# Block-diagonal keys by a masked product on GpSimd instead of DMA transfers, in a two-layer transformer kernel

## What was changed

One product on GpSimd now writes each block-diagonal tile: the keys, read four times, times a mask `hm` of 128 x 4 that is one where the partition belongs to head j of its group of 32 partitions. The tiles become four heads wide (`kbd1` 128 x 1024 where it was 128 x 4096, `kbdc` 128 x 960 where it was 128 x 3840), and each group of 32 partitions holds its own four heads. A matmul of the scores contracts over the 32 rows of one group: four of 256 columns for the windows where there were two of 512, and one of 480 columns as before for the cross attention. The order of the window scores is by groups of four heads with both sequences, and `d1`, `m1`, `p1T` follow it. The two products stand in GpSimd's order after the third normalisation and ahead of the first `swiglu`. The 32 transfers of each pair and the two memsets go; DVE makes the mask by one reduction of the identity at the start.

```diff
@@ sync @@
-            def spread(dst, src, moved):
-                for h in range(NH):
-                    sp.dma_start(dst[D * h:D * h + D, :, h, :], src[D * h:D * h + D, :, :]).then_inc(moved, 16)
-            def window_keys(w):
-                sp.wait_ge(k1T_ok, after(w, 1))
-                sp.wait_ge(pe_S1, after(w - 1, 4))
-                spread(kbd1, k1T, kbd1_in)
-            def cross_keys(w):
-                sp.wait_ge(kcT_ok, after(w, 1))
-                sp.wait_ge(pe_Sc, after(w - 1, 8))
-                spread(kbdc, kcT, kbdc_in)
@@ gpsimd @@
-                g.memset(kbdc[:, :, :, :], 0.0).then_inc(zero_ok, 1)
+            def blocks(dst, src, n):
+                return g.tensor_tensor(dst[:, :, :, :].rearrange("p j b t -> p j (b t)"),
+                                       src[:, :, :].rearrange("p b t -> p (b t)")[:, None, :].to_broadcast([C, 4, n]),
+                                       hm[:, :, None].to_broadcast([C, 4, n]), ALU.mult)
+            def window_blocks(w):
+                pool.wait_ge(hm_ok, 1)
+                pool.wait_ge(k1T_ok, after(w, 1))
+                pool.wait_ge(pe_S1, after(w - 1, 4))
+                blocks(kbd1, k1T, TP).then_inc(kbd1_ok, 1)
+            def cross_blocks(w):
+                pool.wait_ge(kcT_ok, after(w, 1))
+                pool.wait_ge(pe_Sc, after(w - 1, 8))
+                blocks(kbdc, kcT, 2 * LC).then_inc(kbdc_ok, 1)
...
                     normalise(mv3_ok, ln3_ok, z3_ok, x3, mv3, ln3, z3, EPS1, i3)
+                if 1 in live:
+                    window_blocks(i1)
+                    cross_blocks(i1)
+                if 3 in live:
                     swiglu(i3, 0)
@@ vector @@
+            v.tensor_reduce(hm[:, :], ident[:, :].rearrange("p (g j d) -> p j g d", j=4, d=D), AX.XY, ALU.add) \
+                .then_inc(hm_ok, 1)
...
-                v.memset(kbd1[:, :, :, :], 0.0).then_inc(zero_ok, 1)
@@ tensor, window_scores(w, t) @@
-                for h in range(2):
-                    n = S1_BANK[t]
-                    r = mm(ps[64 * h:64 * h + 64, 512 * n:512 * n + 512], q1T[:, b, WIN * h:WIN * h + WIN],
-                           kbd1[:, b, 8 * q:8 * q + 8, WIN * h:WIN * h + WIN])
+                g = slice(32 * t, 32 * t + 32)
+                for b in range(2):
+                    o = 512 * S1_BANK[t] + 256 * b
+                    for h in range(2):
+                        w_ = slice(WIN * h, WIN * h + WIN)
+                        r = mm(ps[64 * h:64 * h + 64, o:o + 256], q1T[g, b, w_], kbd1[g, :, b, w_])
@@ tensor, cross_scores(w, t) @@
-                mm(bank(SC_BANK[t], L, 0, 4 * LC), qcT[:, b, :], kbdc[:, b, 4 * c:4 * c + 4, :]
-                   .rearrange("p h k -> p (h k)")).then_inc(pe_Sc, 1)
+                g = slice(32 * c, 32 * c + 32)
+                mm(bank(SC_BANK[t], L, 0, 4 * LC), qcT[g, b, :], kbdc[g, :, b, :]).then_inc(pe_Sc, 1)
```

More of the change, by code:

```diff
@@ L119, in pixart_layers_kernel @@
         k1T = sb("k1T", C, 2, L)
-        kbd1 = sb("kbd1", C, 2, NH, L)
+        kbd1 = sb("kbd1", C, 4, 2, L)
         vbd1 = sb("vbd1", 128, 2 * 2 * NG, 2, 32)
-        m1 = sb("m1", L, 2, NH)
-        d1 = sb("d1", L, 2, NH, WIN)
+        m1 = sb("m1", L, NG, 2, 4)
+        d1 = sb("d1", L, NG, 2, 4, WIN)
         ones1 = sb("ones1", 128, 2, 32)
@@ L126, in pixart_layers_kernel @@
         x1w = sb("x1w", L, 2, C)
-        p1T = sb("p1T", 128, 2, NH // 2, L)
+        p1T = sb("p1T", 128, NG, 4, L)
         o1T = sb("o1T", C, 2, L)
@@ L134, in pixart_layers_kernel @@
         qcT = sb("qcT", C, 2, L)
-        kbdc = sb("kbdc", C, 2, NH, LC)
+        kbdc = sb("kbdc", C, 4, 2, LC)
+        hm = sb("hm", C, 4)
         S = sb("S", L, 2, NH, LC)
@@ L188, in pixart_layers_kernel @@
         x4_out, = sems("x4_out")
-        kbd1_in, kbdc_in = sems("kbd1_in kbdc_in")
+        kbd1_ok, kbdc_ok, hm_ok = sems("kbd1_ok kbdc_ok hm_ok")
         pe_z0, pe_q0, pe_v0, pe_S0, pe_P0T, pe_ev, pe_rl = sems("pe_z0 pe_q0 pe_v0 pe_S0 pe_P0T pe_ev pe_rl")
@@ L275, in pixart_layers_kernel @@
         N_MODS = NE * 2 + 2 + 12
-        N_ZERO = 8
+        N_ZERO = 6
         N_ROW_LOADS, N_SMALL, N_BIG = 13, 8, 5
@@ L384, in body @@
                     values_to_B(i2)
-                if 1 in live:
-                    window_keys(i1)
                 if 2 in live:
                     x_to_M(i2)
-                if 1 in live:
-                    cross_keys(i1)
                 if 3 in live:
@@ L487, in norm_top @@
                                 rc[:, h:h + 4, None].to_broadcast([L, 4, LC]), ALU.mult).then_inc(P_ok, 1)
+            def blocks(dst, src, n):
[6 more added lines that the diff above has]
+                pool.wait_ge(pe_S1, after(w - 1, 4))
+                pool.sem_inc(passed, 1)
+                blocks(kbd1, k1T, TP).then_inc(kbd1_ok, 1)
+            def cross_blocks(w):
+                pool.wait_ge(kcT_ok, after(w, 1))
+                pool.wait_ge(pe_Sc, after(w - 1, 8))
+                pool.sem_inc(passed, 1)
+                blocks(kbdc, kcT, 2 * LC).then_inc(kbdc_ok, 1)
             def columns(dst, copied, a, b, pair):
@@ L567, in _ @@
             r.then_inc(zero_ok, 1)
+            dve.wait_ge(id_ok, 1)
+            v.tensor_reduce(hm[:, :], ident[:, :].rearrange("p (g j d) -> p j g d", j=4, d=D), AX.XY, ALU.add) \
+                .then_inc(hm_ok, 1)
             dve.wait_ge(su_pe, 1)
@@ L710, in window_shift @@
             def window_shift(w, t):
-                b, q = t // 2, t % 2
-                sc = bank(S1_BANK[t]).rearrange("p (h k) -> p h k", k=WIN)
+                sc = bank(S1_BANK[t]).rearrange("p (x k) -> p x k", k=WIN)
+                m = m1[:, t, :, :].rearrange("p b h -> p (b h)")
                 dve.wait_ge(pe_S1, after(w, 4, t + 1))
-                v.tensor_reduce(m1[:, b, 8 * q:8 * q + 8], sc, AX.X, ALU.max).then_inc(m1_ok, 1)
+                v.tensor_reduce(m, sc, AX.X, ALU.max).then_inc(m1_ok, 1)
                 dve.wait_ge(m1_ok, after(w, 4, t + 1))
-                v.tensor_tensor(d1[:, b, 8 * q:8 * q + 8, :], sc, m1[:, b, 8 * q:8 * q + 8, None]
-                                .to_broadcast([L, 8, WIN]), ALU.subtract).then_inc(d1_ok, 1)
+                v.tensor_tensor(d1[:, t, :, :, :].rearrange("p b h k -> p (b h) k"), sc,
+                                m[:, :, None].to_broadcast([L, 8, WIN]), ALU.subtract).then_inc(d1_ok, 1)
             def window_norm(w):
@@ L912, in p1T_copy @@
             def p1T_copy(w, t):
-                b, q = t // 2, t % 2
                 act.wait_ge(pe_p1T, after(w, 4, t + 1))
-                a.copy(p1T[:, b, 4 * q:4 * q + 4, :], bank(P1T_BANK[t]).rearrange("p (k t) -> p k t", t=L)) \
-                    .then_inc(p1T_ok, 1)
+                a.copy(p1T[:, t, :, :], bank(P1T_BANK[t]).rearrange("p (k t) -> p k t", t=L)).then_inc(p1T_ok, 1)
             def z_copy(i, b):
@@ L942, in window_keys @@
                 act.wait_ge(pe_qk1, after(w, 1))
-                act.wait_ge(kbd1_in, after(w - 1, 16 * NH))
+                act.wait_ge(kbd1_ok, after(w - 1, 1))
                 a.activation(k1T[:, :, :], two(bank(1, C, TP, 2 * TP)), ACT.Identity, bias=col("b_qkv", 1)) \
@@ L954, in cross_keys @@
                 act.wait_ge(pe_ckv, after(w, 1))
-                act.wait_ge(kbdc_in, after(w - 1, 16 * NH))
+                act.wait_ge(kbdc_ok, after(w - 1, 1))
                 a.activation(kcT[:, :, :], two(bank(3, C, 0, 2 * LC)), ACT.Identity, bias=col("b_kv", 0)) \
@@ L1032, in window_exp @@
             def window_exp(w, t):
-                b, q = t // 2, t % 2
                 act.wait_ge(d1_ok, after(w, 4, t + 1))
-                a.activation(d1[:, b, 8 * q:8 * q + 8, :], d1[:, b, 8 * q:8 * q + 8, :], ACT.Exp, scale=SC1) \
-                    .then_inc(E1_ok, 1)
+                a.activation(d1[:, t, :, :, :], d1[:, t, :, :, :], ACT.Exp, scale=SC1).then_inc(E1_ok, 1)
             def queries_copy(w):
@@ L1301, in window_scores @@
                 pe.wait_ge(q1T_ok, after(w, 1))
-                pe.wait_ge(kbd1_in, after(w, 16 * NH))
-                b, q = t // 2, t % 2
+                pe.wait_ge(kbd1_ok, after(w, 1))
                 if t == 0:
@@ L1325, in window_T @@
                 pe.wait_ge(E1_ok, after(w, 4, t + 1))
[L1326 to L1329, removed]
+                for b in range(2):
+                    for q in range(2):
+                        n = 2 * b + q
+                        r = back_to(bank(P1T_BANK[t], 128, L * n, L * n + L),
+                                    d1[:, t, b, 2 * q:2 * q + 2, :].rearrange("p h k -> p (h k)"))
                 r.then_inc(pe_p1T, 1)
@@ L1343, in window_values @@
                                     r = mm(ps[32 * gq:32 * gq + 32, o:o + WIN], lhsT,
-                                           p1T[:, b, 2 * gq + q, WIN * h:WIN * h + WIN], q == 0, q == 1)
+                                           p1T[:, gq, 2 * b + q, WIN * h:WIN * h + WIN], q == 0, q == 1)
                 r.then_inc(pe_o1, 1)
```

(6 more changed lines are left out.)

## What the kernel has to compute

```python
# self attention in windows of 64 tokens
qkv = jnp.roll(h @ w_qkv + b_qkv, -SHIFT, axis=1).reshape(B, 2, 64, 3, 16, 8)
scores = jnp.einsum('bnqhd,bnkhd->bnhqk', q, k) / sqrt(8)
attn = softmax(scores)
# cross attention with the 16 largest scores of each row
scores = jnp.einsum('bqhd,bkhd->bhqk', q, k) / sqrt(8)      # 128 x 120 for each head
top_s, top_i = jax.lax.top_k(scores, 16)
attn = softmax(top_s)
```

## Where the time went without the edit

| what | before |
| --- | --- |
| span of the profiled execution | 540.2 us |
| PE busy | 426.4 us (79%) |
| DVE busy | 408.9 us (76%) |
| ACT busy | 342.4 us (63%) |
| POOL busy | 259.6 us (48%) |
| mean granted TensorE clock | 0.918 of full speed |
| transfers `kbd<-k1T` | 128 of 8.0 KB |
| transfers `kbdc<-kcT` | 128 of 7.5 KB |
| memset of `kbd1` on DVE, once | 3.47 us |
| memset of `kbdc` on POOL, once | 3.29 us |
| iteration of the loop from 267 to 329 us: DVE, PE, ACT, POOL busy | 56.9, 54.5, 47.6, 34.4 us |

### Its profile

One profiled execution on the slowest core, in us unless ns is written; L12 is line 12 of the kernel. 1 busy time (PEld: TensorE's weight loads), 2 busy tenths in 40 slices (PEclk: granted clock), 3 DMA queues, 4 the chain that ended last, 5 costly groups with the idle time before them and its releaser, 6 DMA issues. The chain is left out here.

```text
span 540.2 us, 13328 instructions
## 1 busy us (share of the span) xinstructions
PE 426.4 (79%) x3497; PEld 297.5 (55%) x3497; DVE 408.9 (76%) x2038; ACT 342.4 (63%) x800; POOL 259.6 (48%) x428
## 2 busy tenths in 40 slices
PE   2685669759899978988998799889998984766346
PEld 2564527436756765666566656565667543534234
DVE  1323043899989998979898989798999899498900
ACT  0424526548778867967787778777887773566233
POOL 4500200425575566635754575457554563637432
PEclk9759679989999999989999999999999998698568
DMA  7200000101010101010101010101010001000000
GB/s 248 69 1 20 6 11 14 30 22 29 2 32 21 38 2 33 23 34 1 32 21 35 1 31 21 36 1 30 21 36 12 5 21 36 19 2 20 1 2 10
DMA packets 21417, 13.88 MB, mean 26 GB/s; under 512 B 6228, under 2 KB 20874, under 8 KB 21354
## 3 DMA queue, kind: packets, MB, share of 16 engines
q1 hardware_dynamic: 17650, 9.22, 6.6%
q10 hardware_dynamic: 3112, 1.97, 1.3%
q0 software_dynamic: 592, 2.03, 1.0%
HBM read 6.06 MB, written 1.05 MB: 13 GB/s over the span
## 5 line engine op out<-in xcount | busy, mean ns | idle before, releaser
L467 POOL TENSOR_TENSOR E_<-S,top 128x480 f32<-128x480 f32 x64 | 63.8, 1002 | 76.1 <-DVE top L624 75.8
L486 POOL TENSOR_TENSOR P<-E_,rc 128x480 f32<-128x480 f32 x64 | 66.8, 1059 | 20.4 <-DVE E_ L643 13.2
L624 DVE MAX8 top<-S 128x8 f32<-128x120 f32 x256 | 53.4, 270 | 16.2 <-ACT S L938 16.0
L636 DVE MATCH_REPLACE8 Sb<-top,S 128x120 f32<-128x120 f32 x256 | 65.5, 267 | 0.0
L628 DVE MATCH_REPLACE8 S<-top,S 128x120 f32<-128x120 f32 x256 | 65.5, 266 | 0.0
L1195 PE MATMUL ps<-kbdc,qcT 128*128 128x480 f32 x128 | 59.6, 575 | 0.7 <-ACT qcT L1040 0.7
L632 DVE MAX8 top<-S 128x8 f32<-128x120 f32 x256 | 53.0, 268 | 0.0
L1198 PE MATMUL ps<-ident,P 128*120 128x128 f32 x256 | 42.4, 299 | 11.7 <-POOL P L486 11.2
L1198 PEld LDWEIGHTS ps<-ident,P 128*120 128x120 f32 x256 | 32.4, 150 | 27.4 <-issue 16.0
L1195 PE MATMUL ps<-kbd,q1T 128*64 128x512 f32 x128 | 37.2, 685 | 11.7 <-issue 11.5
L430 POOL TENSOR_SCALAR ln<-mv 128x2 f32<-128x2 f32 x32 | 9.0, 281 | 74.3 <-issue 68.1
(11 more groups left out here) (206 smaller groups left out, 1048.3 us busy)
## 6 DMA issues: line engine op xcount, KB each, us to landing
kbd<-k1T SPq DMA_DIRECT2D x128, 8.0 KB
kbdc<-kcT SPq DMA_DIRECT2D x128, 7.5 KB
ew<-in_L_xcond_e_w ACTq DMA_DIRECT2D x1, 1152.0 KB
xM<-xA SPq DMA_DIRECT2D x8, 128.0 KB, 2.1
xB<-xM SPq DMA_DIRECT2D x8, 128.0 KB
c<-in_ctx SPq DMA_DIRECT2D x8, 120.0 KB, 2.2
vcM<-vcA SPq DMA_DIRECT2D x8, 120.0 KB, 2.9
vcB<-vcM SPq DMA_DIRECT2D x8, 120.0 KB, 2.5
```

What stands on the lines that cost most here:

```text
L467: g.tensor_tensor(E_[:, h:h + 4, :], S[:, b, h:h + 4, :], top[:, b, h:h + 4, 0:1].to_broadcast([L, 4, LC]), ALU.subtract) \
L486: g.tensor_tensor(P[:, b, h:h + 4, :], E_[:, h:h + 4, :], rc[:, h:h + 4, None].to_broadcast([L, 4, LC]), ALU.mult).then_inc(P_ok, 1)
L624: v.max(top[:, b, h, 0:8], S[:, b, h, :]).then_inc(max1_ok, 1)
L636: v.match_replace(Sb[:, h, :], top[:, b, h, 8:16], S1[:, h % 4, :], GONE).then_inc(rep2_ok, 1)
```

## Measured

The edit cost 1.4% of the run time.

The changed kernel took 549.92 us (median of 4 runs, 548.74 to 551.85), the kernel before 541.4 us in the same comparison. The ratio is 1.0137, with a 95% interval of 1.0112 to 1.0162: by this ratio slower by 7.4 us, where 532.7 us was forecast.

A forecast was written before the change was run, and what follows sets the result against it. The prediction took VectorE to bound the loop, with key transfers mattering only in the fill. From 541.4 us it took 6.8 for the wait, 0.9 for slow scores and 1.0 for memsets and small waits: 532.7 us, range 526 to 537.

The forecast's parts named there:

- Matmuls over 32 rows stream as many columns as before, so I expect no other time of them.: Score matmuls in every iteration: 32 rows instead of 128 were taken to add no time, so the sum had no term.
- The two products, estimated at 4.35 us, fit into 4.33 us of GpSimd's idle time.: In the loop, GpSimd products of 2.25 and 2.1 us were to fit its idle time almost exactly.
- The fill: Iteration 1: TensorE's whole wait for the window keys goes, 6.8 us, and slow first scores after it, 0.9 us.
- 1 us for the memsets and small waits: A further gain of 1 us, counted for the memsets and small waits without a closer place.
- In iteration 2 TensorE's wait for the keys is hidden, and little is to be had in the loop.: The 4.26 us wait leaves VectorE no idle time before the prototypes' maximum; loop scores start without recorded idle time.
- The length of an iteration.: In the loop, VectorE was taken to be busy nearly all of each 62 us.
- The way to a slower kernel: Products take 6.5 us, delaying swiglu, TensorE and VectorE by 2.2 us in six iterations: about 546 us; slower 0.04.
- The sum without the two costs: Whole kernel: the forecast of 532.7 us, with no term for a lower TensorE clock or VectorE held up.

## Afterwards

### Why the prediction was wrong

The main cause of the measured outcome is that the matmuls of the scores went from 128 to 32 rows. The columns are the same, but over 32 rows TensorE was granted 2.4 GHz less often: its mean clock fell from 0.918 to 0.869. With everything else of the change kept and the same matmuls taken over 128 rows of the same tiles, the clock was 0.927 and the time 540.41 us, a ratio of 0.9981 instead of 1.0137. The second cause is that the two products hold up VectorE. With the products cut to 32 elements per partition and the matmuls over 128 rows, both causes away, the kernel took 533.22 us. From there the rows alone cost 14.7 us, and the full products alone 8.1 us; each costs less when the other is there already (8.4 and 1.9 us).

**"Matmuls over 32 rows stream as many columns as before, so I expect no other time of them."** This is the step that failed. The time of these matmuls at a given clock is indeed no longer; what the prediction left out is what they do to the clock of all matmuls behind them. It cost 8.4 us as the kernel stands and 14.7 us with the products cut small. The windows of the kernel after show the clock on the way (length, busy us of PE, PEld, DVE, ACT and POOL with instructions, granted clock, DMA share, GB/s):

```profile
90.00:95.00 5.00, 2.02 (x11) 0.66 (x9) 3.38 (x14) 1.86 (x4) 1.51 (x5) 0.93 0.20 53
95.00:100.00 5.00, 3.66 (x9) 2.05 (x12) 4.86 (x35) 2.21 (x5) 2.15 (x4) 0.50 0.23 75
100.00:105.00 5.00, 4.35 (x13) 1.51 (x8) 5.00 (x35) 3.84 (x7) 4.37 (x8) 0.50 0.00 2
105.00:110.00 5.00, 5.00 (x22) 3.23 (x23) 5.00 (x31) 2.88 (x7) 0.40 (x1) 0.50 0.01 3
```

Two us after the start of the cross scores at 92.44 us the clock goes to 1.2 GHz, and the rest of the stage, 128-row matmuls among it, runs at half rate until after 110 us. Between 100 and 425 us the mean clock is 0.93, with 0.98 before. The loss is not one of being done too soon. With all scores on the same 32 rows, where they no longer run side by side on different groups, the kernel took 556.98 us. There 24 records of the window scores took 2.81 us at 2.4 GHz, just as over 128 rows, and 0.53 us of idle time followed in both; then the clock was at 1.2 GHz with 32 rows and at 2.4 GHz with 128. And TensorE was busy all the time from 100 to 110 us at 1.2 GHz. How the chip counts was not tested, only that the rows matter. The Trainium skill, "TensorE: Matmul & The Clock Gate", section "What's actually happening", says that the gate is set by how busy TensorE has been lately. By busy time alone the kernel with all scores on the same 32 rows would have kept the clock as the one with 128 rows did; the measurement, 0.50 with TensorE busy for as long, decides against reading it so.

**The two products, estimated at 4.35 us, fit into 4.33 us of GpSimd's idle time.** True of GpSimd, wrong as a price: the sum had no term for what they do to VectorE. The products took 1.89 and 1.97 us, less than estimated, and GpSimd's next product, `u`, came on time (11.5 us after the keys, before 11.4). But they hold up VectorE, which is busy for 49.9 of the 54.8 us of an iteration of the loop. The select, its product of `Sb` and `E_`, takes 1.59 us instead of 0.65 us where it meets one. Added alone to the kernel before, the products cost 5.7 us (548.16 us), and the selects grew by 6.1 us in sum. Beside the slow clock the cost of the products, 1.9 us, is not clear of the noise. The Trainium skill, "SBUF — State Buffer", section "SBUF: two separate sides", says that a GpSimd operation that reads SBUF and a VectorE operation with two inputs in SBUF take a shared pair of ports exclusively, each for a whole instruction. The trace agrees: this select reads `Sb` and `E_` from SBUF and ends at 272.08 us, 0.52 us after the product that it met ended at 271.56, while MATCH_REPLACE8 during the first product and MAX8 during the second keep their 0.27 us.

**The fill: 7.7 us for TensorE's wait of 6.83 us in iteration 1 and the slow records after it.** The mechanism was right. VectorE's first maximum of the window scores came 8.7 us earlier (65.42 for 74.12 us), helped by scores that now run side by side (1.21 us for 24 records). The slow records were sized too small, at 0.9 us: twelve records that had taken 4.80 us at a granted clock of 0.58 gave way to 24 of half the columns in 2.81 us over 128 rows, 2.0 us less. From the keys of iteration 1 to those of iteration 2 it was 8.6 us less with both costs away (37.3 for 45.9 us), and 5.5 us less in the changed kernel.

**1 us for the memsets and small waits.** No run shows this term. The keys of iteration 1 came 0.3 us later than before in the changed kernel (58.83 for 58.51 us) and 2.2 us earlier in the one with both costs away, where two memsets were back on GpSimd.

**In iteration 2 TensorE's wait for the keys is hidden, and little is to be had in the loop.** It held: with both costs away, the six iterations from 2 to 8 took 322.9 us, before 321.7.

**The length of an iteration.** I took 62 us for one iteration of the loop; the keys' activations lie about 55 us apart. No term of the sum used it. The way to a slower kernel that I had named, about 546 us, came near the measured time by luck: it had longer products and a late `swiglu`, and neither came about.

**The sum without the two costs**: 532.7 us were forecast, and 533.22 us measured with the products cut to 32 elements and the matmuls over 128 rows. That they agree so closely is partly luck: in one execution of each the fill was 10.9 us shorter, where 8.7 us were forecast in all, and 1.4 us went back behind it. Both costs lie in what the change adds, not in what it removes.

### What to carry to other kernels

A matmul with fewer rows is not free just because it streams no more columns: look at the granted clock, and where the rows can be had, keep them. Work that fits into idle time of GpSimd can still cost time on VectorE; before work is moved there, list the VectorE operations with two inputs in SBUF that run in the same stretch. A gain at a wait in the fill is a single gain, while a cost in an iteration is paid each time. Here that was 10.9 us once, with both costs away, against 9.9 us lost over six iterations and 3.2 us in the drain.

### What the runs showed of the hardware

- Matmuls of 32 rows on different groups of rows run side by side. At a granted clock of 1.00 six records of 480 columns took 1.08 us on three groups, and 2.65 us over 128 rows; 24 records of 256 columns took 1.21 us on three groups and 2.81 us on one. The Trainium skill, "TensorE: Matmul & The Clock Gate", section "Measured speedup vs the span model", gives 3.07 times for four tiles of 32 rows; these three groups show 2.45 and 2.32 times.
- With 24 records of 2.81 us in both, 32 rows were followed by a granted clock of 0.50 and 128 rows by one of 1.00. TensorE busy for 10 us without a break, the first 6 with 32-row matmuls alone, stayed at 1.2 GHz. The whole kernel was granted 0.862 and 0.869 with all scores over 32 rows, 0.890 with the window scores alone over 32, and 0.927 with none.
- Side by side was worth 4.0 us here (1.0137 against 1.0211), less than the 12.5 us that 32 rows on one group cost against 128 rows (1.0211 against 0.9981).
- A VectorE operation of 128x480 with two inputs in SBUF took 0.65 us alone and 1.59 us when it met a GpSimd product of 1.88 us.
